# Single-bank maxima, a fourth score bank and a transposing gather in two differential attentions

**Profile.** One profiled execution on the slowest core, in us unless ns is written; L12 is line 12 of the kernel. 1 busy time (PEld: TensorE's weight loads), 2 busy tenths in 40 slices (PEclk: granted clock), 3 DMA queues, 4 the chain that ended last, 5 costly groups with the idle time before them and its releaser, 6 DMA issues. The chain is left out here.

```text
span 1772.1 us, 27542 instructions
## 1 busy us (share of the span) xinstructions
PE 1485.7 (84%) x9070; PEld 794.3 (45%) x9129; DVE 1042.7 (59%) x2279; ACT 941.1 (53%) x2173; POOL 386.6 (22%) x526
## 2 busy tenths in 40 slices
PE   4797667999999968684699999998598786999989
PEld 4345653555555567584222222223397452323245
DVE  6477532343433454423888888885722667888566
ACT  3454434444444444222388888887322434888743
POOL 1231540000000054474130202010277000212100
PEclk8697787999999979697699999999699897999989
DMA  2000744120300073753330303000364304223000
GB/s 79 5 1 8 226 122 123 21 72 1 72 1 1 6 227 114 228 172 105 92 84 1 84 1 103 1 1 2 123 183 119 97 9 133 70 57 75 1 1 24
DMA packets 96726, 125.97 MB, mean 71 GB/s; under 512 B 14560, under 2 KB 65376, under 8 KB 96208
## 3 DMA queue, kind: packets, MB, share of 16 engines
q1 hardware_dynamic: 86704, 105.49, 21.0%
q0 software_dynamic: 7936, 16.27, 3.4%
q10 hardware_dynamic: 1952, 2.49, 0.6%
HBM read 87.41 MB, written 36.80 MB: 70 GB/s over the span
## 5 line engine op out<-in xcount | busy, mean ns | idle before, releaser
L2270 DVE TENSOR_REDUCE MAXI<-psum 128x2 f32<-128x1024 f32 x384 | 450.0, 1217 | 69.8 <-PE psum L1995 68.3
L2164 ACT ACTIVATE EX<-psum 128x512 f32<-128x512 f32 x768 | 409.7, 605 | 97.8 <-PE psum L2016 97.0
L2760 ACT ACTIVATE EX<-psum 128x512 f32<-128x512 f32 x256 | 149.3, 599 | 172.1 <-PE psum L2690 172.1
L2698 PE MATMUL psum<-EX,N 128*128 128x512 f32 x512 | 239.0, 610 | 0.0
L2016 PE MATMUL psum<-QM,KM 64*128 64x512 bf16 x768 | 219.5, 388 | 8.7 <-DVE REST L2261 1.2
L2026 PE MATMUL psum<-EX,VST 128*32 128x512 f32 x1536 | 204.6, 604 | 4.0 <-ACT OT L2178 3.3
L1995 PE MATMUL psum<-KM,QS 64*128 64x512 bf16 x768 | 174.9, 406 | 39.1 <-DVE MAXI L2270 19.8
L2813 DVE COPY OT<-psum 128x512 f32<-128x512 f32 x64 | 44.3, 692 | 187.6 <-PE psum L2698 187.6
L2698 PEld LDWEIGHTS psum<-EX,N 128*128 128x128 f32 x512 | 93.3, 192 | 120.0 <-issue 119.6
L1147 POOL DMA_INDIRECT m_XG<-rows,m_ROWS x124 | 120.8, 974 | 105.0 <-DVE m_ROWS L1375 54.8
L1183 PE MATMUL psum<-m_XT,m_W 128*128 128x128 f32 x992 | 140.2, 287 | 0.0
(11 more groups left out here) (340 smaller groups left out, 2022.9 us busy)
## 6 DMA issues: line engine op xcount, KB each, us to landing
m_W<-in_w_dram SPq DMA_DIRECT2D x124, 256.0 KB
parts<-PART SPq DMA_DIRECT2D x24, 384.0 KB, 2.6
m_DOWN<-in_w_dram SPq DMA_DIRECT2D x32, 256.0 KB, 4.6
parts<-PART SPq DMA_DIRECT2D x24, 256.0 KB, 2.5
rows<-N SPq DMA_DIRECT2D x16, 256.0 KB, 3.0
N<-y SPq DMA_DIRECT2D x16, 256.0 KB, 4.1
QS<-parts SPq DMA_DIRECT2D x32, 128.0 KB, 3.9
QS<-parts SPq DMA_DIRECT2D x14, 256.0 KB, 5.9
```

The lines of the kernel that those rows point to most:

```text
L2164: act.activation(EX[:, n % 2, kt, MAPS[j], :], bank_of(("score", n, i)), ACT.Exp, scale=SM_SCALE).then_inc(S["exp"].sem, 1)
L2270: dve.tensor_reduce(MAXI[:, n % 2, qt, columns], pair(i), AX, ALU.max, negate=True).then_inc(S["reduced"].sem, 1)
L2698: last = pe.matmul(banks[4 + j], N[:, n // per_b * TB + kt, :], EX[:, n % 2, kt, j, :], start=kt == 0, stop=kt == TB - 1)
L2760: act.activation(EX[:, n % 2, kt, j, :], bank_of(("score", n, i)), ACT.Exp, scale=SM_SCALE, accum_out=SUMS[:, n % 2, j, kt:kt + 1]).then_i ...
```

**Starting point.**

| what | value |
|---|---|
| median of 3 runs | 1843.8 us |
| profiled execution, span from first to last instruction (its own device time is not listed apart) | 1772.1 us |
| granted TensorE clock, mean over the span | 0.909 of full speed |
| busy over the span: TensorE, VectorE, ScalarE, GpSimd | 1485.7, 1042.7, 941.1, 386.6 us |
| kind 2, from 900 to 1000 us: TensorE, VectorE, ScalarE | 94.68, 87.03, 83.40 us, clock 1.00 |
| kind 3, from 1500 to 1600 us: TensorE, VectorE, ScalarE | 92.65, 82.46, 83.18 us, clock 1.00 |
| first and last reduction to maxima start at | 863.5 and 1667.5 us |

**Task.**

```python
q, k, v = split(x @ w_qkv)                  # 16 heads of width 8; q and k split into halves of 4
a1 = softmax(q1 @ k1.T * scale); a2 = softmax(q2 @ k2.T * scale)   # 512 x 512 per head
out = (a1 - lam * a2) @ v
out_n = out / rms(out) * norm_w * 0.2
x = x + reorder(out_n) @ wo
```

**Patch.** Each peak tile is one map in one bank instead of two maps in a pair; three banks (0, 1, 2) hold peaks, and bank 3 joins the ring of banks 5, 6, 7. The reductions to maxima become 16 an item of 512 elements instead of 8 of 1,024. The peaks run 24 single tiles ahead. The gather is four transposes an item group into a whole bank instead of four products with a selection matrix, whose load and constant go; VectorE then copies out with one copy for each item of the group (two in kind 2, one in kind 3). The tables that order TensorE's stream are new.

```diff
-        SEL = sb("SEL", [P, GW])
-        LEAD = 12
-        AHEAD_OF = {2: (0, 2, 4, 6, 7, 10, 12, 13), 3: (0, 2, 3, 6, 6, 10, 12, 13)}[kind]
-        AT_PLACE = (11, 14)[:stacks]
-        AT_VALUE = {2: (4, 9, 11, 14), 3: (4, 9, 12, 14)}[kind]
+        PAIRED = {2: False, 3: False}[kind]
+        PW = 2 if PAIRED else 1
+        PK = 16 // PW
+        PEAKS = 2 if PAIRED else 3
+        LEAD = 24 // PW
+        AHEAD_OF = {2: (0, 0, 3, 3, 3, 4, 5, 6, 7, 8, 9, 11, 11, 12, 13, 14), 3: (0, 1, 2, 3, 3, 4, 6, 6, 7, 8, 10, 10, 12, 12, 14, 14)}[kind]
+        AT_PLACE = {2: (9,), 3: (10, 12)}[kind]
+        AT_VALUE = {2: (4, 7, 11, 14), 3: (4, 8, 10, 14)}[kind]
...
-        AT_GATHER = 7
+        AT_GATHER = 6
...
+        RING = (5, 6, 7) if PAIRED else (5, 6, 7, 3)
+
         def bank_of(u):
-            return banks[5 + turn[u] % 3]
+            return banks[RING[turn[u] % len(RING)]]

-        def pair(p):
-            return psum[:, p % 2 * 2:p % 2 * 2 + 2, :]
+        def peaks_at(p):
+            return psum[:, p % PEAKS * PW:p % PEAKS * PW + PW, :]
...
-                    if 8 * n + i >= 2:
-                        pe.wait_ge(S["reduced"].sem, at8("reduced", n, i - 2))
-                    for k in range(2):
-                        r, buf, g, m = where(n, MAPS[2 * jp + k])
-                        last = pe.matmul(pair(i)[:, k, :], QS[r, buf, g, qt * P:(qt + 1) * P], KM[r, buf, g, m, :],
+                    if PK * n + i >= PEAKS:
+                        pe.wait_ge(S["reduced"].sem, at_peak("reduced", n, i - PEAKS))
+                    for k in range(PW):
+                        r, buf, g, m = where(n, MAPS[PW * jp + k])
+                        last = pe.matmul(peaks_at(PK * n + i)[:, k, :], QS[r, buf, g, qt * P:(qt + 1) * P], KM[r, buf, g, m, :],
                                          start=True, stop=True)
...
                     for qt in range(TB):
-                        last = pe.matmul(out[:, qt * GW:(qt + 1) * GW], OT[:, qt * P:(qt + 1) * P], SEL[:],
-                                         start=True, stop=True)
+                        last = pe.transpose(out[:, qt * P:(qt + 1) * P], OT[:, qt * P:(qt + 1) * P], self.ident[:])
...
-                    dve.tensor_reduce(MAXI[:, n % 2, qt, columns], pair(i), AX, ALU.max,
+                    dve.tensor_reduce(MAXI[:, n % 2, qt, columns], peaks_at(PK * n + i), AX, ALU.max,
                                       negate=True).then_inc(S["reduced"].sem, 1)
...
-                    dve.tensor_copy(OS[:, b % 2, :, 4 * GROUP * g:4 * GROUP * (g + 1), :],
-                                    bank_of(("gather", u, 0))[:, 0:TB * GW].rearrange("p (t j w) -> p t j w", t=TB, w=W)
-                                    ).then_inc(S["kept"].sem, 1)
+                    turned_out = bank_of(("gather", u, 0)).rearrange("p (t j s) -> p t j s", t=TB, j=4)
+                    for q in range(GROUP):
+                        at = 4 * (GROUP * g + q)
+                        last = dve.tensor_copy(OS[:, b % 2, :, at:at + 4, :], turned_out[:, :, :, 16 * q:16 * q + W])
+                    last.then_inc(S["kept"].sem, 1)
```

More of the change, by code:

```diff
@@ L102, in constants @@
     c["f3sel"] = np.repeat(np.tile(np.eye(E, dtype=np.float32), (3, 1)), H3, axis=1)
[L103 to L109, removed]
     return c
@@ L1776, in diff_attention @@
         per_bg = per_b // GROUP
-        GW = 4 * GROUP * W
         copies = (((0, (0, 1, 2)), (1, (3, 5)), (2, (4,))), ((0, (2, 3, 4)), (1, (1, 5)), (2, (0,))))
@@ L1812, in diff_attention @@
         TUNED = REST[:, 0, :].rearrange("p (t c) -> p t c", c=C)
-        aux = [(WQK[:], f"wqk{kind}"), (WV[:], f"wv{kind}"), (WO[:], f"wo{kind}"), (NW[:], f"nw{kind}"),
-               (SEL[:], f"sel{kind}")]
+        aux = [(WQK[:], f"wqk{kind}"), (WV[:], f"wv{kind}"), (WO[:], f"wo{kind}"), (NW[:], f"nw{kind}")]
         BO = None
@@ L1904, in diff_attention, with at_peak @@
         after = turn[("gather", groups - 1, 0)]
-        OUT = [banks[i] for i in ((3, 5 + (after + 1) % 3, 5 + (after + 2) % 3, 3) if kind == 2 else (3, 0, 1, 3))]
+        spare = [i for i in RING if i not in (5, RING[after % len(RING)], RING[(after - 1) % len(RING)])]
+        spare2 = [RING[(after + 1) % len(RING)], RING[(after + 2) % len(RING)]]
+        OUT = [banks[i] for i in ((0, 1, spare2[0], spare2[1]) if kind == 2 else
+                                  (3, 0, 1, 3) if PAIRED else (0, 1, 2, spare[0]))]
         def sums_of(part):
             return slice(0, (B - 1) * TB * G) if part == 0 else slice((B - 1) * TB * G, NT * G)
-        def at8(name, n, i):
-            return S[name].at(8 * n + i + 1)
+        def at_peak(name, n, i):
+            return S[name].at(PK * n + i + 1)
         def at16(name, n, i):
@@ L1960, in bank_free @@
                     r = turn[u]
-                    if r < 3:
+                    if r < len(RING):
                         return
-                    user = ring[r - 3]
+                    user = ring[r - len(RING)]
                     if user[0] == "score":
@@ L1977, in peak @@
                 def peak(n, i):
-                    qt, jp = divmod(i, 2)
+                    qt, jp = divmod(i, 4 // PW)
                     if n == 0 and i == 0:
@@ L2050, in turn_rows @@
                     if b == 0:
-                        pe.wait_ge(S["reduced"].sem, S["reduced"].at(8 * items))
+                        pe.wait_ge(S["reduced"].sem, S["reduced"].at(PK * items))
                     pe.wait_ge(S["post"].sem, S["post"].at(6 * b + 4))
@@ L2086, in _ @@
                 pe.wait_ge(filled.sem, filled.at(2))
-                for p in range(LEAD - 2):
-                    peak(*divmod(p, 8))
+                for p in range(LEAD - PEAKS):
+                    peak(*divmod(p, PK))
                 pe.wait_ge(S["qk_rest"].sem, S["qk_rest"].at(2))
@@ L2091, in _ @@
                     place(0, s)
-                for p in range(LEAD - 2, LEAD):
-                    peak(*divmod(p, 8))
+                for p in range(LEAD - PEAKS, LEAD):
+                    peak(*divmod(p, PK))
                 for n in range(items):
                     for i in range(16):
-                        for p in range(8 * n + LEAD, min(8 * (n + 1) + LEAD, 8 * items)):
-                            if AHEAD_OF[p - 8 * n - LEAD] == i:
-                                peak(*divmod(p, 8))
+                        for p in range(PK * n + LEAD, min(PK * (n + 1) + LEAD, PK * items)):
+                            if AHEAD_OF[p - PK * n - LEAD] == i:
+                                peak(*divmod(p, PK))
                         score(n, i)
@@ L2264, in reduce @@
                 def reduce(n, i):
-                    qt, jp = divmod(i, 2)
+                    qt, jp = divmod(i, 4 // PW)
                     if i == 0 and n >= 2:
                         dve.wait_ge(S["negated"].sem, S["negated"].at(n - 1))
-                    dve.wait_ge(S["peak"].sem, at8("peak", n, i))
-                    columns = slice(MAPS[2 * jp], MAPS[2 * jp + 1] + 1, MAPS[2 * jp + 1] - MAPS[2 * jp])
-                    dve.tensor_reduce(MAXI[:, n % 2, qt, columns], pair(i), AX, ALU.max,
+                    dve.wait_ge(S["peak"].sem, at_peak("peak", n, i))
+                    own_maps = MAPS[PW * jp:PW * jp + PW]
+                    columns = slice(own_maps[0], own_maps[-1] + 1, max(own_maps[-1] - own_maps[0], 1))
+                    dve.tensor_reduce(MAXI[:, n % 2, qt, columns], peaks_at(PK * n + i), AX, ALU.max,
                                       negate=True).then_inc(S["reduced"].sem, 1)
@@ L2378, in _ @@
                 for p in range(LEAD):
-                    reduce(*divmod(p, 8))
+                    reduce(*divmod(p, PK))
                 for n in range(items):
@@ L2383, in _ @@
                             keep(ended(n - 2))
-                        if 8 * n + i + LEAD < 8 * items:
-                            reduce(*divmod(8 * n + i + LEAD, 8))
+                        for p in range(PK * n + LEAD + i * PK // 8, PK * n + LEAD + (i + 1) * PK // 8):
+                            if p < PK * items:
+                                reduce(*divmod(p, PK))
                         if i == AT_KEEP + 1 and n > per_b and (n - 1) % per_b == 0:
@@ L2434, in negate @@
                 def negate(n):
-                    pool.wait_ge(S["reduced"].sem, at8("reduced", n, 7))
+                    pool.wait_ge(S["reduced"].sem, at_peak("reduced", n, PK - 1))
                     if n:
@@ L2522, in diff_attention @@
         for n in ("peak", "reduced"):
-            S[n].passed(8 * items)
+            S[n].passed(PK * items)
         for n in ("score", "exp"):
```

**Predicted.** The prediction took a ring of short waits among three engines, VectorE nearest its limit, to bound the attention stages. 52 us of waits removed less 38 us of added VectorE work made 14 us faster: 1830 us, range 1802 to 1862.

**Outcome.** Faster: a run takes 1.5% less time than it did.

| | before | after |
|---|---|---|
| median | 1843.03 us (4 runs) | 1815.16 us (4 runs, 1812.12 to 1816.21) |
| ratio, 95% interval | 1 | 0.9845 [0.9829, 0.9862] |
| time of the profiled execution, its span | not listed, 1772.1 us | 1814.19 us, 1812.4 us |
| first attention stage, first to last reduction | 352.8 us | 337.7 us |
| second attention stage | 193.9 us | 181.4 us |

The change made the kernel 27.9 us faster.

The account below looks back on a forecast made before the run.

Parts of the forecast that it names:

- What bounds the stages: In the attention stages no engine is full; a ring of short waits among VectorE, TensorE and ScalarE holds them, VectorE nearest its limit.
- The added VectorE work: 768 reductions at 0.61 us against 384 at 1.13 add 34 us; second copies behind first-stage gathers add about 4 us.
- The waits taken away: Three quarters of VectorE's 69.8 us of idle time ahead of the reductions, 52 us, was taken to go.
- Why they go, by the forecast: A fourth score bank lets TensorE run one exponential further ahead; a peak needs one free bank of three, not two of four.
- The transposes cost about what the selection products did: At the gathers, replacing selection products by transposes was taken to leave the cost about the same.
- The strongest way to the other side: Reductions stay starved half as long, lone peaks lose their concurrent partner; 38 us paid for 20, about 1862 us; slower: chance 0.31.

**Why the prediction was right in direction and wrong in size.**

The main cause of the outcome: in the two attention stages VectorE's idle time fell from 73.4 to 23.8 us, while cutting its reductions in half added 22.0 us of work. 49.6 - 22.0 = 27.6 us, and the kernel became 27.9 us faster (ratio 0.9845). Those waits went because three things came together: peaks (the first scores, which feed the maxima) placed mostly singly among the scores, a fourth bank for the scores, and a gather that takes 0.59 us of TensorE's stream in place of 1.05. Peaks of a single bank freed the bank for it, and gave nothing by themselves: with four peak banks, three score banks, the transposing gather and the old order the ratio was 1.0016. The forecast was 14 us, 1830 us; the direction was right, the size half.

- **What bounds the stages**: short waits round a ring of three engines, with VectorE nearest to its limit. This held: with most of the waits gone VectorE is 97% busy in the first stage, from 88%.
- **The added VectorE work, put at 38 us (34 for the reductions, 4 for copies): this term failed.** Measured were 22.0 us in the stages. One reduction of 512 elements was put at 0.61 us, from a copy whose record is 692 ns. Its own record is 681 ns, and without a gap one follows the other after 0.5985 us (21 in a row took 12.65 us, one 0.68). Over 768 reductions the 0.01 us is most of what the 34 us had too much: 768 x 0.5985 less 384 x 1.133 (four old ones in a row took 4.62 us, one 1.22) is 24.5 us, and the measured busy times, 474.3 less 450.0 us, give 24.3. The copies of the first stage went from 6.4 to 7.1 us, not up by 4. Together the rows grew by 25 us; neighbouring instructions overlap more than before, which takes off the other 3.
- **The waits taken away, put at 52 us, three quarters of the 69.8 us ahead of the reductions**: VectorE lost 49.6 us of idle time, but the size came by luck. Ahead of the reductions only 34.6 us went (69.8 to 35.2), half and not three quarters. Most of the rest, 6.5 + 5.4 us, stood ahead of the copies behind the gathers, which the forecast left out.
- **Why they go, by the forecast: a fourth score bank, and one free bank of three for a peak, so that TensorE is blocked less ahead of both.** Half of this failed: in the first stage TensorE waited less for exponentials, but its wait ahead of the peaks doubled, from 77.0 to 157.3 us, as VectorE was now full. And the reason left out the order. With banks and gather as changed and TensorE's old order the kernel was 2.09% slower than before; with the new order and gather and three score banks it was 0.50% faster; with all of them, 1.55%. Putting only the peaks back at their old places, two or more in a row, lengthened the stages by 55.0 us: three banks cannot take the clumps, TensorE's one stream stands still with a score behind the blocked peak, and ScalarE's waits for scores in the first stage went from 35.4 to 71.9 us.
- **"The transposes cost about what the selection products did": this step failed too; it put at nothing a part that was worth nearly half of the gain.** Their records are alike in length (286 and 279 ns), but a product makes two matmul records and two weight loads, a transpose one. With the products put back in the changed kernel it took 15 us more by the ratios, 11.7 us in the stages. That kernel is 0.75% faster than before, 13.8 us, which is what was forecast for the whole change; but its added work is 24.4 us and its lost idle time 40.3, not 38 and 52, so two misses cancelled. The transposes put alone into the kernel before gave nothing (0.9998 [0.9982, 1.0014]): there most of the wait moved from VectorE's copies to its reductions.
- **The strongest way to the other side, 1862 us: reductions starved half as long as before, lone peaks without a concurrent partner, 38 us paid for 20**: it did not come. Half of the 69.8 us would be 35 us, so the 20 us had no working of their own; 34.6 us is what went. The peaks did not lose their partner: a score now starts beside a peak (956.19 and 956.18 us), and TensorE's busy time in the first stage fell from 327.3 to 310.0 us. With the peaks at their old places these banks do reach the other side: 73.6 us of idle VectorE and 1.61% slower than before.

On cutting instructions, the Trainium skill, Perfetto Trace Analysis, Optimizing Scalar/DVE Operations, says that breaking them up may let work finish sooner where VectorE is not saturated but makes others wait. The runs here agree only in part: halves of reductions with four peak banks, three score banks, the transposing gather and the old order took as much idle time away (70.5 to 48.6 us) as work they added (22.5 us), and the time stood at 1.0016 [1.0004, 1.0028].

On the transposes, the Trainium skill, TensorE: Matmul & The Clock Gate, Part 4: PE-mode transpose, gives about 275 ns for a 128 by 128 bf16 transpose within a kernel. The f32 transposes here come close to that, with a median record of 273 ns; the saving was in the number of records.

**What to carry to other kernels.**

When work is cut finer, the added cost is the fixed part of every further instruction. Here two halves take 1.197 us and the whole 1.133 us, so it is 0.064 us, 384 times; an error of 0.01 us in the cost of one half grows with the 768 of them, so take it from a record of the same operation where there is one. Buffers of an engine that feeds two others in one ordered stream are worth what the order makes of them: try a new split of banks only together with places that hand out one buffer's work at a time. Here time saved on TensorE at the gathers counted only once the other waits in the ring were short; measure each part in the final layout, too.

**What the runs showed of the hardware.**

Each f32 product of the gather (128 by 128 weights, 72 columns) appears as two weight loads and two matmuls, while an f32 transpose through the identity appears as one of each: 1.05 against 0.59 us of TensorE's stream for four. Reductions from PSUM in a gapless row took 0.60 us for 512 elements and 1.13 us for 1,024, so two halves cost 6% more than the whole.
